# A second group normalisation in the turned layout: scale and shift by partition, and a filter that carries the scale

## The chip, the cores and the metric

The kernel runs on the 8 cores of one Trainium2 chip. Each core computes one image of a batch of 8, and the cores exchange nothing. The metric is device time in microseconds of the slowest core. Engines are called as in the profile: PE (TensorE, with PEld for its weight loads), DVE (VectorE), ACT (ScalarE), POOL (GpSimd) and SP (SyncE, which here only issues DMAs). All data are float32.

## The reference, cut to what matters

The input x is (8, 32, 32, 64). Two convolution layers follow each other; each takes the group-normalised input (32 groups of two channels, over the whole image) and is added to the un-normalised one:

```python
# layer 1: a diffusion solver
g, g1 = relu(bn(dwconv(h, wg))), relu(bn(dwconv(h, wg1)))     # two depthwise 3x3 gates
gy, gx = sobel(h)
Dx, Dy = 1 / (gy * gy / 4 + 1), 1 / (gx * gx / 4 + 1)
for _ in range(5):                                             # five explicit steps
    h = D * (c0 * h0 - 2 * E * h + cm_x * roll(h, 1, axis=2) + cp_x * roll(h, -1, axis=2)
             + cm_y * roll(h, 1, axis=3) + cp_y * roll(h, -1, axis=3)) + D * 2 * DT * fsrc
y = relu(bn(h, out_gamma, out_beta, out_mean, out_var))

# layer 2: a deformable 3x3 convolution of the normalised sum
wi = conv(x, w_offset) + b_offset                              # 27 numbers a pixel
o1, o2, m = split(wi, 3)                                       # offsets in y and x, mask
sampled = (v00 * (1 - dy) * (1 - dx) + v01 * (1 - dy) * dx
           + v10 * dy * (1 - dx) + v11 * dy * dx) * sigmoid(m) # zero outside the image
out = einsum("bkcp,fck->bfp", sampled, filt)

def _gn(v, G=32, eps=1e-05):
    g = v.reshape(B_, H_, W_, G, C_ // G)
    m = jnp.mean(g, axis=(1, 2, 4), keepdims=True)
    s = jnp.var(g, axis=(1, 2, 4), keepdims=True)
    return ((g - m) / jnp.sqrt(s + eps)).reshape(v.shape)

x = x + layer_1(_gn(x))
x = x + layer_2(_gn(x))
```

## The kernel before

**Two layouts.** A core's image is held as `x1`, 128 partitions x 512: a partition is a row (32) of one of four vertical strips, and the 512 columns are 8 pixels by 64 channels. In the turned layout a partition is a channel of an even or an odd pixel column, and the 512 columns are 4 pairs of pixel columns by 128 (strip and row). PE turns one into the other with four 128x128 flips (`flip`, L1213).

**Stages.** The first normalisation and the gates take the first 28 us; the five steps of the solver run to 54 us and end in the turned layout. `normed_output` (L1083) writes the relu of the result, turned, into `squares2`, which has the name `y_T`, and its sum by partition into `out_sum`. Then comes the second normalisation: `turn_back` (L1451) flips `y_T` back, `final_add` (L816) adds it to `x1`, `group_sum` (L1216) makes the sums of each group with a matmul by `ones`, `centre` (L574) subtracts the mean (`xc2`), `squares_of` (L1045) squares, `sum_squares` (L569) reduces to 32 groups, a second `group_sum` adds over the partitions, `variance`, `norm_root` and `scale` (L583, L1050, L589) make the reciprocal of the root with one Newton step and multiply, giving `xn2`. From `xn2` two paths start. `turn` (L1255) flips it, ACT and DVE copy it in three row shifts to `xT` (`turned_main` L1055, `turned_edges` L657), and `offsets` (L1339) convolves. And SP writes it to a DRAM image (`write_side`, L441), from which 32 window reads (`read_sources`, L459; three of four by SP, one by POOL) fetch the `sources` of the eight groups of columns.

**The sampling.** From the offsets DVE and ACT make hat weights (`near_distances_y`, `near_hats_x`, `near_hats_y`), and for each of 8 groups DVE multiplies them out (`product`, L864, pieces w), PE flips (`flip_weights`, fl), ACT copies (`copy_flipped`, fc), and PE sums the window (`sum_pass`, sp). DVE and ACT copy the sums (cm, cs), two groups at a time go through the filter (`filter_pair`, pf), DVE copies the result (`copy_pair`, cy) and PE adds it to the residual (`add_pair`, pa). One piece, `flag` (L836), finds whether any offset reaches outside the window; it waits for a matmul of PE (`mostT`), and the first `add_pair` waits for it.

**What sets the order.** Each engine runs its own list, written out by hand (`DVE_PIECES`, `ACT_PIECES`, `PE_PIECES`, L98 to L116), strictly in that order; semaphores join them. POOL and SP run their code as it stands. `warm<n>` in PE's list stands for n matmuls of no use (`warm_up`, L1310). `FILLS` says which bank a piece of PE fills and which piece empties it.

## Time and profile before

| | |
|---|---|
| Median of 3 runs | 109.93 us (109.75 to 110.13) |
| Profiled execution | 108.97 us, span 107.2 us on its slowest core (spans 106.6 to 107.2) |
| PE matmul, PE weight load | 92.2 us (86%), 77.6 us (72%) |
| DVE | 64.1 us (60%) |
| ACT | 42.7 us (40%) |
| POOL | 15.1 us (14%) |
| Chain that ended last | PE 41%, DVE 31%, ACT 7%, issue 7%, DMA 6% |

Busy time is what an engine's instructions took together, as a share of the span. PE's contains the warming matmuls. The chain is followed back from the last instruction to what released each step; "issue" is time in which nothing that the profile shows was waited for. Times inside the span count from its first instruction.

### The profile page before, as it was taken

The numbers are of one execution on the slowest core, as the hardware profiler recorded it, in microseconds if no ns is written. First come the engines' busy times: TensorE is split into PE (matmuls) and PEld (weight loads), VectorE is DVE, ScalarE is ACT, GpSimd is POOL, SyncE is SP. The second block draws the span as 40 slices with busy tenths as digits, with TensorE's granted clock in tenths as the row PEclk, the third lists the DMA queues.
The fourth block names the chain that finished last, engine by engine and source line by source line (L and its number), as shares of the span: only waits on it lengthen the run. The fifth ranks groups of instructions, "written<-read, shape, count | busy, mean of one in ns | idle before, by whom it ended". The sixth has DMA issues, their size and how long they took to land.

```text
span 107.2 us, 2205 instructions; the slowest of 8 cores (106.6 to 107.2 us)
## 1 busy us (share of the span) xinstructions
PE 92.2 (86%) x856; PEld 77.6 (72%) x856; DVE 64.1 (60%) x136; ACT 42.7 (40%) x87; POOL 15.1 (14%) x29
## 2 busy tenths in 40 slices
PE   6998799999969799999987999959989599999810
PEld 3597568899959688777777788838878388897600
DVE  0166892229879999999835620599991672511320
ACT  5023756494952720000032650372992452560100
POOL 5920200000362510000000008800000000000000
PEclk9999999999999999999999999999999999999997
DMA  2899400000000000000000042984443410000030
GB/s 64 131 251 277 154 7 0 6 0 0 0 0 3 0 6 0 0 0 0 0 6 0 3 98 84 194 220 110 101 105 95 96 36 6 0 0 0 17 83 7
DMA packets 6354, 5.79 MB, mean 54 GB/s; under 512 B 2194, under 2 KB 5608, under 8 KB 6344
## 3 DMA queue, kind: packets, MB, share of 16 engines
q1 hardware_dynamic: 5720, 4.79, 18.1%
q0 software_dynamic: 416, 0.75, 3.0%
q8 instruction: 7, 0.11, 0.4%
q10 hardware_dynamic: 208, 0.10, 0.3%
q14 instruction: 3, 0.02, 0.1%
HBM read 5.01 MB, written 0.63 MB: 53 GB/s over the span
## 4 chain that ended last, share of the span: by engine, by line
PE 41%; DVE 31%; ACT 7%; issue 7%; DMA 6%; SPq 3%; DVEq 0%
PE banks L1211 26%; PE banks L1214 15%; DMA const<-const_in 6%; DVE weights L874 3%; DVE prod L795 2%; DVE prod L777 2%; SPq L483 2%; DVE coef L860 1%; DVE banks L754 1%; DVE xn L598 1%; ACT L1043 1%; DVE prod L801 1%; DVE prod L814 1%; DVE masked L882 1%; ACT squares L1087 1%
## 5 line engine op out<-in xcount | busy, mean ns | idle before, releaser
L1211 PE MATMUL banks<-ones 128*128 128x128 f32 (+1 forms) x96 | 17.1, 329 | 1.1 <-DVE ones L602 1.1
L1211 PEld LDWEIGHTS banks<-ones 128*128 128x128 f32 x96 | 13.4, 212 | 3.6 <-issue 2.4
L1214 PE MATMUL banks<-const,prod 128*128 128x128 f32 x102 | 14.4, 281 | 0.7 <-DVE prod L810 0.6
L1211 PE MATMUL banks<-turned,sources 112*64 112x96 f32 x192 | 12.2, 256 | 2.3 <-DVE both_T L889 1.3
L1211 PEld LDWEIGHTS banks<-turned,sources 112*64 112x64 f32 x192 | 10.8, 136 | 3.9 <-ACT turned L1104 3.4
L1214 PEld LDWEIGHTS banks<-const,prod 128*128 128x128 f32 x102 | 11.0, 142 | 3.2 <-DVE prod L810 0.9
L1104 ACT ACTIVATE turned<-banks 112x384 f32<-112x384 f32 x24 | 10.1, 488 | 6.6 <-PE banks L1214 6.6
L1211 PE MATMUL banks<-conv_w,xT 128*128 128x192 f32 (+2 forms) x60 | 10.6, 337 | 0.0
L1214 PE MATMUL banks<-const,weights 128*112 128x128 f32 x72 | 9.7, 277 | 1.0 <-DVE weights L874 1.0
L1211 PEld LDWEIGHTS banks<-conv_w,xT 128*128 128x128 f32 x60 | 9.9, 190 | 0.9
L874 DVE TENSOR_TENSOR weights<-coef,hats_x 128x1008 f32<-128x1008 f32 (+2 forms) x9 | 9.8, 1084 | 0.3
L1214 PEld LDWEIGHTS banks<-const,weights 128*112 128x112 f32 x72 | 7.7, 133 | 2.3 <-DVE weights L874 1.4
L468 POOL DMA_DIRECT2D sources<-image x8 | 4.5, 600 | 26.9 <-DMA image<-xn 26.9
L1043 ACT ACT_TABLE_LOAD x5 | 6.4, 1283 | 1.3 <-PEq L1754 1.2
L1087 ACT ACTIVATE squares<-banks,bn_shift,bn_scale 128x512 f32<-128x512 f32 x1 | 0.8, 777 | 14.7 <-PE banks L1214 14.7
L1081 ACT ACTIVATE coef_T<-banks 128x512 f32<-128x512 f32 x7 | 4.0, 598 | 3.7 <-PE banks L1214 3.5
L882 DVE COPY masked<-banks 64x384 f32<-64x384 f32 x4 | 2.2, 546 | 4.4 <-PE banks L1211 4.4
L1112 ACT ACTIVATE masked<-banks 128x384 f32<-128x384 f32 x4 | 2.0, 491 | 7.0 <-PE banks L1211 7.0
L1211 PE MATMUL banks<-masked,filt 128*64 128x128 f32 (+1 forms) x48 | 3.5, 277 | 0.5 <-DVE masked L882 0.5
L1060 ACT ACTIVATE xT<-banks 128x496 f32<-128x496 f32 (+1 forms) x6 | 3.1, 589 | 1.7 <-PE banks L1214 1.7
L801 DVE TENSOR_TENSOR prod<-coef,banks 128x504 f32<-128x504 f32 x6 | 3.8, 671 | 0.0
L1211 PEld LDWEIGHTS banks<-xn,const 128*128 128x128 f32 x26 | 3.2, 192 | 0.7 <-issue 0.5
(172 smaller groups left out, 145.0 us busy)
## 6 DMA issues: line engine op xcount, KB each, us to landing
sources<-image SPq DMA_DIRECT2D x24, 84.0 KB
const<-const_in SPq DMA_DIRECT2D x3, 384.0 KB, 6.2
sources<-image POOLq DMA_DIRECT2D x8, 84.0 KB, 3.6
image<-xn SPq DMA_DIRECT2D x4, 64.0 KB, 1.7
off_w<-offw_in SPq DMA_DIRECT2D x1, 202.5 KB, 7.3
const<-const_in SPq DMA_DIRECT2D x1, 192.0 KB, 4.5
filt<-filt_in SPq DMA_DIRECT2D x1, 192.0 KB, 6.6
out_dram<-x1b SPq DMA_DIRECT2D x4, 48.0 KB, 1.7
```

The lines of the kernel that those rows point to most:

```text
L468: engine.dma_start(sources[0:WINDOW, t, b, :, :].rearrange("p k c -> p (k c)"), window)\
L483: sp.dma_start(const[:, a:b], const_in[:, a:b]).then_inc(s_const[i], 16)
L777: ins = dve.tensor_tensor(prod[:, right:right + WC], k[:, TO_RIGHT * WC:(TO_RIGHT + 1) * WC], h, ALU.mult)
L801: dve.tensor_tensor(dst, wc(k[:, i * WC:(i + 1) * WC])[:, :, a:C - 1 + a], wc(h)[:, :, a:C - 1 + a], ALU.mult).then_inc(s_prod, 1)
L874: dve.tensor_tensor(dst, hats_y[:, first:end, :].unsqueeze(3).to_broadcast(shape), hats_x[:, first:end, :].unsqueeze(2).to_broadcast(shape ...
L882: dve.tensor_copy(masked_T[g % MASKED_RING][0:C, THREE:], mid_ps[g % 2]).then_inc(s_mid_sums, 1)
L1043: act.activation(unused[:, i:i + 1], one, after)
L1060: ins = act.activation(*shifted_rows(rows(xT[:, int(what[-1]) - 1, dh, 0:PAIRS * P]), rows(bank(what)), dh), ACT.Copy)
L1081: act.activation(coef_T[:, TURNED_COEF[what], :], bank("t" + what), ACT.Copy).then_inc(s_act, 1)
L1104: act.activation(turned[g % 2][0:WINDOW, c * THREE:(c + 1) * THREE], scratch(c, g)[0:WINDOW, 0:THREE], ACT.Relu)\
L1211: return pe.matmul(dst, lhsT, rhs, start=start, stop=stop, skip_group_check=True)
L1214: return pe.matmul(dst, data, moved, start=start, stop=stop, is_transpose=True, skip_group_check=True)
```

## The change

The second normalisation is computed in the turned layout. The input is turned once, early (`xt`), giving `x_T` and its sums; `y_T + x_T` is the layer's output, turned (`x1_T`). The mean and the mean square come out of two matmuls with a new constant matrix `average`, already one number for each partition, so reciprocal root, scale and shift are 128x1 instructions. The three row shifts are written straight from `x1_T` with scale and shift as operands. The DRAM image holds `xc2`, which is centred and not scaled, and POOL multiplies the filter by the scale. 17 warming matmuls after the last step become 6. POOL's bias of the offsets moves behind its own-factor work, and `flag` moves behind `cm+2` and `cy+0`. The constants grow by one 128x128 matrix, in the part that holds the shifts.

```diff
 DVE_PIECES = """
 ...
-prod2+0 seed3+0 px3+0 py3+0 prod3+0 seed4+0 px4+0 py4+0 prod4+0 rows2+0 final+0 mean2+0 rowsq2+0 var2+0 scale2+0
-edges2+0 hy+0 hx+0 w+0 hy+1 w@0 hx+1 w+1 pos+0 w+2 cm+0
+prod2+0 seed3+0 px3+0 py3+0 prod3+0 seed4+0 px4+0 py4+0 prod4+0 x1T+0 final+0 rows2+0 var2+0 scale2+0
+edges2+0 mean2+0 hy+0 hx+0 w+0 hy+1 w@0 hx+1 w+1 pos+0 w+2 cm+0
 ACT_PIECES = """
 ...
-edgec+0 tF+0 tL+0 tR+0 tC+0 tB+0 tU+0 tO+0 relu+0 squares2+0 root2+0 main2+0 zc+0
+edgec+0 tF+0 tL+0 tR+0 tC+0 tB+0 tU+0 tO+0 xt+0 relu+0 nmean+0 squares2+0 root2+0 main2+0 zc+0
...
         def write_side(engine, s):
-            engine.wait_ge(s_xn2, 1)
+            engine.wait_ge(*emptied("sum2"))
             engine.dma_start(image[3:3 + H, (3 + s * WS) * C:(3 + (s + 1) * WS) * C],
-                             xn2[s * H:(s + 1) * H, :]).then_inc(s_image, 16)
+                             xc2[s * H:(s + 1) * H, :]).then_inc(s_image, 16)
...
         def _(pool):
+            first_own_sums()
             pool.wait_ge(s_offb, 16)
...
-            first_own_sums()
+            pool.wait_ge(s_filt, 16)
+            pool.wait_ge(s_scale, 1)
+            pool.tensor_scalar(filt[:, :, :].rearrange("p k f -> p (k f)"), filt[:, :, :].rearrange("p k f -> p (k f)"),
+                               scale_T, None, ALU.mult).then_inc(s_filt_scaled, 1)
...
+            def turned_output():
+                dve.wait_ge(s_y, 1)
+                dve.wait_ge(*emptied("xt"))
+                dve.tensor_tensor(x1_T[:, :], y_T, x_T[:, :], ALU.add).then_inc(s_x1_T, 1)
+            def variance_of_output():
+                dve.wait_ge(s_full, full("sq2"))
+                dve.tensor_scalar(var_T, bank("sq2")[:, 0:1], GN_EPS, None, ALU.add).then_inc(s_dve, 1)
+            def scale_of_output():
+                dve.wait_ge(s_sd[1], 1)
+                seq(dve.reciprocal(scale_T, scale_T))
+                seq(dve.tensor_tensor(tmp_T, scale_T, scale_T, ALU.mult))
+                seq(dve.scalar_tensor_tensor(tmp_T, tmp_T, -0.5, var_T, ALU.mult, ALU.mult))
+                seq(dve.scalar_tensor_tensor(scale_T, tmp_T, 1.5, scale_T, ALU.add, ALU.mult))
+                dve.wait_ge(*emptied("meanT"))
+                dve.tensor_tensor(shift_T, minus_mean_T, scale_T, ALU.mult).then_inc(s_scale, 1)
+            def edges_of_output():
+                dve.wait_ge(s_scale, 1)
+                for dh in ROW_ORDER:
+                    for parity, slot, to, of in ((slice(0, C), PAIRS - 1, 0, 1), (slice(C, P), 0, 1, 0)):
+                        dst, src = rows(xT[parity, 1, dh, EDGE_T]), rows(x1_T[parity, slot * P:(slot + 1) * P])
+                        n = SIDES - 1
+                        ins = dve.tensor_scalar(*shifted_rows(dst[:, to:to + n, :], src[:, of:of + n, :], dh),
+                                                scale_T[parity, :], shift_T[parity, :], ALU.mult, ALU.add)
+                    ins.then_inc(s_edges_T, 1)
...
+            def minus_mean():
+                act.wait_ge(s_full, full("meanT"))
+                act.activation(minus_mean_T, bank("meanT")[:, 0:1], ACT.Copy, scale=-1.0).then_inc(s_act, 1)
+                act.wait_ge(*emptied("meanT"))
+            def squares_of_output():
+                act.wait_ge(s_x1_T, 1)
+                act.activation(unused_squares[:, :], x1_T[:, :], ACT.Square, bias=minus_mean_T, accum_out=square_sum_T)\
+                   .then_inc(s_square[1], 1)
+            def rows_of_output():
+                act.wait_ge(s_scale, 1)
+                for dh in ROW_ORDER:
+                    act.activation(*shifted_rows(rows(xT[:, 1, dh, 0:PAIRS * P]), rows(x1_T[:, :]), dh), ACT.Identity,
+                                   bias=shift_T, scale=scale_T).then_inc(s_rows_T, 1)
...
+            def mean_T():
+                wait_bank_empty("meanT")
+                pe.wait_ge(*emptied("xt"))
+                mm(bank("meanT")[:, 0:1], M["average"], x_sum_T, True, False)
+                pe.wait_ge(s_y, 1)
+                mm(bank("meanT")[:, 0:1], M["average"], out_sum[:, :], False, True).then_inc(s_full, 1)
+            def variance_T():
+                wait_bank_empty("sq2")
+                pe.wait_ge(s_square[1], 1)
+                mm(bank("sq2")[:, 0:1], M["average"], square_sum_T, True, True).then_inc(s_full, 1)
...
                 if j == 0:
-                    pe.wait_ge(s_filt, 16)
+                    pe.wait_ge(s_filt_scaled, 1)
```

PE's list after the last step, before the change (`squares2` is the turned relu, `row_squares2` the sums of squares by group, `x1` the layer's output, `xn2` its normalised form):

```order
L1214 MATMUL banks<-const,squares2 128x128 [waits y_scaled]
L1211 MATMUL banks<-ones 128x128
L1211 MATMUL banks<-image_sums,ones 128x32 [waits bank_emptied_by_act,row_sums2_ready]
L1211 MATMUL banks<-ones 128x128 x7
L1211 MATMUL banks<-row_squares2,ones 128x32 [waits bank_emptied_by_dve,row_squares2_ready]
L1211 MATMUL banks<-x1,const 32x128 [waits layer_added]
L1211 MATMUL banks<-ones 128x128 x5
L1214 MATMUL banks<-const,xn2 128x128 [waits bank_emptied_by_dve,xn2_ready]
L1211 MATMUL banks<-const,xn2 64x128 [waits bank_emptied_by_act]
L1211 MATMUL banks<-off_bias,const 128x216 [waits bias_of_offsets_ready,offw_in]
```

and after it (`stats_T` holds the sums and results by partition):

```order
L1297 MATMUL banks<-stats_T,const 128x1 [waits bank_emptied_by_act]
L1297 MATMUL banks<-out_sum,const 128x1 [waits y_scaled]
L1300 MATMUL banks<-const,squares2 128x128 [waits y_scaled]
L1297 MATMUL banks<-image_sums,ones 128x32 [waits bank_emptied_by_act,row_sums2_ready]
L1297 MATMUL banks<-out_sums,ones 128x32 x2
L1297 MATMUL banks<-ones 128x128 x2
L1297 MATMUL banks<-stats_T,const 128x1 [waits squares2_ready,bank_emptied_by_act]
L1297 MATMUL banks<-x1,const 32x128 [waits layer_added]
L1297 MATMUL banks<-off_bias,const 128x216 [waits bias_of_offsets_ready,offw_in]
```

The flips of `xn2` and its edge matmuls are gone. The matmul of the squares' sum stands behind `sum2` (`image_sums`, `out_sums`), whose input DVE now makes after `final_add`.

DVE's list where `flag` stands, before (`masked2` is the middle sums of group 2, `both_T` the first filtered pair, L839 and L840 are `flag`):

```order
L874 TENSOR_TENSOR weights0<-coef,hats_x 128x1008 [waits weights_flipped,hats_of_x_ready,hats_of_y_ready]
L839 TENSOR_REDUCE most<-banks 1x1 [waits largest_offsets_in_psum]
L840 TENSOR_SCALAR far_flag<-most 1x1 [waits vector_step]
L882 COPY masked2<-banks 64x384 [waits pass_summed]
L889 COPY both_T<-banks 128x128 [waits pair_of_groups_filtered]
L874 TENSOR_TENSOR weights1<-coef,hats_x 128x1008 [waits weights_flipped,hats_of_x_ready,hats_of_y_ready]
```

and after:

```order
L920 TENSOR_TENSOR weights0<-coef,hats_x 128x1008 [waits weights_flipped,hats_of_x_ready,hats_of_y_ready]
L928 COPY masked2<-banks 64x384 [waits pass_summed]
L935 COPY both_T<-banks 128x128 [waits pair_of_groups_filtered]
L885 TENSOR_REDUCE most<-banks 1x1 [waits largest_offsets_in_psum]
L886 TENSOR_SCALAR far_flag<-most 1x1 [waits vector_step]
L920 TENSOR_TENSOR weights1<-coef,hats_x 128x1008 [waits weights_flipped,hats_of_x_ready,hats_of_y_ready]
```

The two copies stand ahead of `flag`; the next `product` still stands behind it.

POOL's list ahead of its window reads, after the change (before it, L550's addition stood ahead of the first of the own sums and there was no L554):

```order
L524 TENSOR_TENSOR own_sums<-gates 128x384 [waits bank_emptied_by_act]
L530 TENSOR_TENSOR own_sums<-own_sums 128x384 [waits own_sums_by_step]
L534 TENSOR_TENSOR coef<-own_sums,d_arr 128x512 [waits d_copied,bank_emptied_by_dve]
L550 TENSOR_TENSOR off_bias<-const,off_b 128x216 [waits const_in4,offb_in]
L554 TENSOR_SCALAR filt<-filt,stats_T 128x384 [waits scale_and_shift_ready,filt_in]
L478 DMA sources<-image 112x1x192 [waits image_borders_cleared,image_written] x8
```

L554 waits for the same semaphore as DVE's edge instructions and ACT's row instructions, and POOL's reads are queued behind it.

## Rows read from the trace of the kernel before

**Rows 1.** Chain that ended last: start us, us, what.
```profile
53.88 0.88 ACT squares L1087 x2
```

**Rows 2.** Timeline after the last step: start, us, engine, line, operation, idle.
```profile
55.50 0.69 DVE L819 TENSOR_TENSOR x<-banks,x 128x512 f32<-128x512 f32 x1 [0.46 <-PE banks L1214]
...
58.51 0.41 PE L1211 MATMUL banks<-row_squares,ones 128*128 128x32 f32 x2 [0.59 <-DVE row_squares L556]
...
59.44 0.35 DVE L594 RECIPROCAL grstd<-grstd 128x32 f32<-128x32 f32 x1 [0.29 <-ACT grstd L1053]
...
62.95 3.50 PEld L1211 LDWEIGHTS banks<-off_w,xT 128*128 128x128 f32 x30
```

**Rows 3.** Timeline, PE's weight loads of sums and of warming matmuls.
```profile
55.64 0.53 PEld L1211 LDWEIGHTS banks<-out_sums,ones 128*128 128x128 f32 x4
56.08 1.64 PEld L1211 LDWEIGHTS banks<-ones 128*128 128x128 f32 x14
```

**Rows 4.** Groups by line and shape: count, busy us, mean ns of one.
```profile
L1087 ACT ACTIVATE squares<-banks,bn_shift,bn_scale 128x512 f32<-128x512 f32 x1 | 0.8, 778 | 14.7 <-PE banks L1214 14.7
L1173 ACT ACTIVATE unused<-scalars 128x1 f32<-128x1 f32 x1 | 0.2, 203 | 0.0
L567 DVE TENSOR_SCALAR out_sums<-const,out_sum 128x64 f32<-128x64 f32 x1 | 0.3, 254 | 1.7 <-ACT squares L1087 1.7
```

**Rows 5.** Timeline, first and last of five DVE operations, each behind the one before.
```profile
7.46 0.17 DVE L612 RECIPROCAL bn_scale<-bn_scale 128x3 f32<-128x3 f32 x1
...
8.25 0.16 DVE L616 TENSOR_TENSOR bn_scale<-bn_scale,taps 128x3 f32<-128x3 f32 x1
```

**Rows 6.** Timeline, two POOL operations and a small one of DVE.
```profile
2.40 3.32 POOL L532 MEMSET xT<- 128x3840 f32 x1
5.10 0.90 DVE L604 TENSOR_SCALAR taps<-taps 128x3 f32<-128x3 f32 x1 [4.09 <-DMA taps<-taps_in]
...
28.18 1.00 POOL L514 TENSOR_TENSOR own_sums<-gates 128x384 f32<-128x384 f32 x1 [15.08 <-ACT gates L1067]
```

**Rows 7.** Timeline, writes and window reads, the first pass and the fourth group's flips.
```profile
61.23 1.70 SPq L444 DMA_DIRECT2D image<-xn  x4
65.23 2.50 SPq L468 DMA_DIRECT2D sources<-image  x3
72.39 1.53 PE L1211 MATMUL banks<-turned,sources 112*64 112x96 f32 x24 [0.87 <-ACT turned L1104]
78.14 1.20 PE L1214 MATMUL banks<-const,weights 128*112 128x128 f32 x9 [0.35 <-DVE weights L874]
```

**Rows 8.** Tile sources: from a DMA's issue to its landing.
```profile
DMA to landing us min/median/max: 2.7/3.7/4.4
```

**Rows 9.** Timeline around the flag.
```profile
83.32 0.38 PE L1211 MATMUL banks<-const,off_most 128*1 128x128 f32 x2
83.73 0.28 DVE L839 TENSOR_REDUCE most<-banks 1x1 f32<-1x128 f32 x1 [3.07 <-PE banks L1211]
84.78 1.19 DVE L874 TENSOR_TENSOR weights<-coef,hats_x 128x1008 f32<-128x1008 f32 x1
85.00 1.50 PE L1211 MATMUL banks<-turned,sources 112*64 112x96 f32 x24 [1.30 <-DVE both_T L889]
```

**Rows 10.** Timeline, POOL's bias and DVE's differences at 12 us.
```profile
12.50 0.60 POOL L539 TENSOR_TENSOR off_bias<-const,off_b 128x216 f32<-128x216 f32 x1 [6.53 <-DMA off_b<-offb_in]
12.76 0.76 DVE L654 TENSOR_TENSOR c<-xn 128x384 f32<-128x384 f32 x1
13.44 0.55 DVE L655 TENSOR_TENSOR force<-xn 128x384 f32<-128x384 f32 x1
```

**Rows 11.** Timeline, PE before its first own sums of the solver.
```profile
37.42 0.66 PE L1214 MATMUL banks<-const,prod 128*128 128x128 f32 x4 [0.63 <-DVE prod L810]
```

**Rows 12.** Waits of DVE, a constant's DMA.
```profile
DVE shift_w L636 <- DMA const<-const_in: 0.8, 1, 0.8
```

**Rows 13.** Stretches: length, busy by engine, granted clock, DMA share, GB/s.
```profile
70.00:72.00 2.00, 0.87 (x7) 0.62 (x6) 1.83 (x5) 1.93 (x5) 0.00 (x0) 1.00 0.82 230
```

More of the change, by code:

```diff
@@ L110 @@
 PE_PIECES = """
-sum1+0 sq1+0 biasm+0 warm3+0 turn+0 gx+0 gy+0 conv0a+0 conv0b+0 conv1a+0 conv0+0 conv1b+0 conv1+0 edge+0 fF+0 fL+0 own+0
+sum1+0 sq1+0 biasm+0 warm3+0 turn+0 gx+0 gy+0 conv0a+0 conv0b+0 conv1a+0 conv0+0 conv1b+0 conv1+0 edge+0 xt+0 fF+0 fL+0 own+0
 stx0+0 fR+0 fC+0 fB+0 sty0+0 fU+0 sto0+0 fO+0 stf1+0 stx1+0 sty1+0 sto1+0 stf2+0 stx2+0 sty2+0 sto2+0 stf3+0 stx3+0
-sty3+0 sto3+0 stf4+0 stx4+0 sty4+0 sto4+0 warm2+0 back+0 warm1+0 sum2+0 warm7+0 sq2+0 yb+0 warm5+0 turn2+0 warm2+0 off+0 offb+0
+sty3+0 sto3+0 stf4+0 stx4+0 sty4+0 sto4+0 warm2+0 meanT+0 back+0 sum2+0 warm2+0 sq2+0 yb+0 warm2+0 off+0 offb+0
 latew8+0 fl0+0 fl1+0 fl2+0 sp+0 fl0+1 fl1+1 fl2+1 fl0+2 fl1+2 fl2+2 sp+1 fl0+3 fl1+3 fl2+3 sp+2 pf+0
@@ L206, in build_program @@
         xn = sb("xn", [P, WC])
-        xn2 = sb("xn2", [P, WC])
+        x_T = sb("x_T", [P, WC])
+        x1_T = sb("x1_T", [P, WC])
+        unused_squares = sb("unused_squares", [P, WC])
+        stats_T = sb("stats_T", [P, 8])
+        x_sum_T, minus_mean_T, square_sum_T, var_T, scale_T, tmp_T, shift_T = (stats_T[:, i:i + 1] for i in range(7))
         xT = sb("xT", [P, 2, 3, SLOTS * P])
@@ L966, in _ @@
                 elif name == "var2":
-                    variance(2)
+                    variance_of_output()
                 elif name == "scale1":
@@ L970, in _ @@
                 elif name == "scale2":
-                    scale(2, grouped(xn2[:, :])).then_inc(s_xn2, 1)
-                elif name in ("edges1", "edges2"):
+                    scale_of_output()
+                elif name == "edges2":
+                    edges_of_output()
+                elif name == "edges1":
                     turned_edges(name)
@@ L1293, in first_gradient_y, with spread @@
                 mm(dst[:, inner], M["diff"], sum_x, stop=True).then_inc(s_full, 1)
-            def spread(dst, moved, w3, width, first, last, stop):
+            def spread(dst, moved, w3, width, first, last, stop, flipped=False):
                 by_col = lambda a: a.rearrange("p (w c) -> p w c", c=width)
@@ L1344, in offsets @@
                 for i, dh in enumerate(ROW_ORDER):
-                    moved_rows(2, i)
-                    ins = spread(dst, xT[:, 1, dh, :], off_w[:, dh, :], OFFS, first, last, i == 2)
+                    pe.wait_ge(s_edges_T, i + 1)
+                    pe.wait_ge(s_rows_T, i + 1)
+                    ins = spread(dst, xT[:, 1, dh, :], off_w[:, dh, :], OFFS, first, last, i == 2, True)
                 ins.then_inc(s_full, 1)
@@ L1449, in step_own, with turn_input @@
                 ins.then_inc(s_h, 1)
+            def turn_input():
+                wait_bank_empty("xt")
+                pe.wait_ge(s_xn, 1)
+                for j in range(PAIRS):
+                    ins = flip(pair(bank("xt"), PAIRS - 1 - j), pair(x1[:, :], j), eye, j == 0)
+                ins.then_inc(s_full, 1)
+            def mean_T():
[8 more added lines that the diff above has]
+                mm(bank("sq2")[:, 0:1], M["average"], square_sum_T, True, True).then_inc(s_full, 1)
             def turn_back():
```

66 lines of the change are left out of this document (46 added, 20 removed).

## The prediction

> **What bounds the kernel now.** I read the spans of the cores first: 106.6 to 107.2 us, with granted clocks of 0.983 to 0.995, so no core needs an explanation of its own, and the slowest one can be read for all. The share table names PE with 86%, but many of its matmuls only keep it warm, so the share says little. The chain of waits says more: between the last step of the solver and the convolution of the offsets the work runs through one engine at a time. In the timeline of that stretch the reader sees the relu ending at 53.88 + 0.88 = 54.76 [rows 1], the sum of the layer starting at 55.50, the matmul of the squares at 58.51, the reciprocal at 59.44, and PE's weight loads for the offsets at 62.95 [rows 2]. From 54.76 to 62.95 are 8.19 us, all serial. Behind it the sampling keeps PE, DVE and ACT busy in turn. There the view of PE's waits has one large entry, 1.30 us before the pass at 85.00 [rows 9], and the window reads by DMA run under all of it. So the change is worth what it takes off the 8.19 us, less what the window reads hold back, plus what the move of `flag` does to the 1.30 us.
>
> **The normalisation, step by step.** I start at 54.76 on the clock of the profiled execution.
>
> Mean and squares. PE's matmul of `out_sum` costs what the two-pass matmul at 58.51 costs, 0.41 [rows 2], ACT's copy of one column 0.20 [rows 4], and two hand-overs some 0.1: 55.50. DVE's addition for `x1_T` is a 128x512 addition of 0.69 like the one in [rows 2], and ends at 55.49 beside it. The squares with their accumulator are like the relu with its own, 0.88 [rows 1]: 56.40. Before, the squares came out at about 57.7.
>
> The queue on PE. Their matmul could start at 56.4, but it does not. PE's order has `sum2` ahead of it, and DVE makes its input after `final_add`. The turn-back stands behind the mean's matmul, two weight loads of 0.53 / 4 = 0.13 [rows 3], so `final_add` moves from 55.50 to 55.76 and ends at 56.45; `out_sums` (0.25 [rows 4], its start overlapping a little) gives 56.65. `sum2` is three matmuls, six weight loads of 0.13, 0.79. Two warming matmuls are four loads of 1.64 / 14 = 0.117 [rows 3], 0.47. Then 0.41 for the matmul itself: 56.65 + 0.79 + 0.47 + 0.41 = 58.32. Against 58.51 + 0.41 = 58.92 that is only 0.60 earlier. Some 1.5 us of the possible gain stays in this queue.
>
> Scale and shift. `var2` on one column 0.16, the root 0.20 [rows 4], three hand-overs 0.1: the reciprocal starts at 58.78. The five operations by partition are like the five on 128x3, from 7.46 to 8.25 + 0.16, 0.95 [rows 5]: scale and shift are ready at 59.73. Before, four operations and the 128x512 multiplication ended at 61.2, and a flip of four matmuls and a bank copy came behind. Now ACT's first row instruction reads SBUF and carries scale and bias; the nearest row is the relu with both, 0.78 [rows 4], up to 60.55. The second and third, at the same price, stay ahead of PE, which takes 3.50 / 3 = 1.17 for a shift [rows 2]. Edges are shorter, see next. The table of the sigmoid is loaded behind the rows, at about 62 to 63.5, before the offsets are in the bank at 64.2. PE's other work until then (blocks of the layer, two warmings, bias, some 1.8 us from 58.3) just fits. So the loads for the offsets start at 60.55 at the best, 2.40 earlier than 62.95.
>
> **Edges, POOL and the image.** The same semaphore that frees ACT's rows frees DVE's six edge instructions and POOL's multiplication of the filter. No row has a DVE instruction with one SBUF input of 96 columns; 0.16 [rows 5] and 0.25 [rows 4] bound it, and I take 0.2 for the first two and 0.17 in the pitch of the others. For POOL's 128x384 the addition of that size costs 1.00 [rows 6], and at the rate of the fill, 3.32 / 3840, it would be 0.33; with one input I take 0.7. During the fill a DVE instruction on three columns took 0.90 [rows 6] where its like take 0.17 [rows 5]: it ended after the fill did, at 5.72. So I expect that DVE's first edge instruction runs, then POOL's goes, and DVE waits 0.7 for it. The first edge pair is then ready at 59.73 + 0.04 + 0.4 + 0.7 = 60.87, after ACT's row, and the gain falls from 2.40 to 2.10. From below the wait is 0, from above 1.0.
>
> The Trainium skill, page "SBUF — State Buffer", section "Who interferes with whom", has this as a rule: a DVE instruction in a two-port mode and a GpSimd instruction exclude each other, the second one waiting for the whole of the first. By it the gain here is 2.10 or less; without it, 2.40. The 0.90 us agree with it.
>
> The centred image comes last on DVE: 59.73 + 1.1 for the first pair with the wait + 0.7 for the other four + 0.69 = 62.2, where the write used to start at 61.23 [rows 7]; it is about 1.0 later (0.3 without POOL's wait). It is queued behind six instructions, and the window reads of both queues behind it. The second of SP's reads started at 65.23, three in 2.50, so the third, the last of the first group, at 66.06 [rows 7]; it landed 2.7 to 4.4 later, 3.7 in the middle [rows 8]: at 69.8. With 1.0 more: 70.8 (69.1 to 71.5). The first pass, at 72.39, waited for ACT's copy [rows 7]; by 2.10 earlier it wants to start at 70.3. It will be 0.5 late, 0 to 1.2. PE has 0.35 to 0.5 to spare before the flips at 78.14, where it waited for DVE's product [rows 7], and DVE needs the first pass's sums only some 0.5 after their end. So I count 0.1 lost, from 0 to 0.8. The later groups' reads come 0.83 x 3 = 2.5 us apart and the passes 3 to 4 us apart, so they are not late.
>
> **The flag.** DVE sat 3.07 us idle until 83.73 for the matmul at 83.32, with both copies that the pass at 85.00 needs queued behind it [rows 9]. Now they run at about 81 and 82.5. The pass can start right behind that matmul, at 83.6. But the product after `flag` still waits for it: 83.73 + 0.39 = 84.12, and 1.19 more, 85.31; PE wants it at 85.2 and used to start its flips at 86.6. So 1.25 us stay, from 1.0 to 1.4. From there to the end PE is nearly without a pause, so it is not given back.
>
> **Small parts.** POOL's bias addition stood at 12.50 beside DVE's differences: 0.76 for the first and 0.55 for the second of the same size [rows 10]. It moves to about 38 us, and 0.2 on the path comes off (0 to 0.2). `xt` adds four flips, some 0.45 us of PE, at 31 us; it goes into the 0.63 that PE waited before 37.42 [rows 11], and would cost up to 0.2 if that cover is short. ACT's turned copy lies in its long idle time before the relu. The constants' DMA held DVE by 0.8 us at 10 us [rows 12]; the part that grew by 64 KB is issued behind it, so nothing, or at the 230 GB/s of [rows 13] up to 0.3. The filter is scaled by 61, needed at about 77.
>
> **The sum.** -2.10 + 0.10 - 1.25 - 0.20 = -3.45. The profiled execution took 108.97 (span 107.2 and 1.8 around it) and becomes 105.5; the median is 109.93, 0.96 above it, and I keep the difference: 106.5 us.
>
> **Rivals.** First, nothing collides: POOL's multiplication falls beside DVE's edges at no cost and the reads come in time. Then it is -2.40 - 1.25 - 0.20, with 0.2 more if the small operations overlap better: 105.9 to 106.1. For it speaks that the operations are short; against it the 0.90 us. Second, the window reads become the bound: if POOL's operation takes 1.0 and the reads of a group land at their slowest, the first pass starts at 71.8, and 1.1 of the gain is lost beyond the cover, about 107.5. For it speaks that the DMA share is 0.82 at 70 to 72 [rows 13]. Third, the flag's 1.25 is not paid, because the chain then meets DVE's product or ACT's copies: 107.7. Fourth, the other side: PE's clock. 17 warming matmuls become 6, and PE now waits around 56 and 60. If the granted clock fell to 1.2 GHz at 60.5, the 3.50 of loads for the offsets would take twice that, and the block matmuls and first flips another 1 us: -3.45 + 4.5 = +1.1, 111.0. It decides from about 3.5 us of PE work at the low level on. Against it: between 70 and 72 PE was busy for 0.87 of 2.00 us and kept 1.00 [rows 13], and I count no stretch after 54.8 with less. The Trainium skill, "TensorE: Matmul & The Clock Gate", section "Part 1: The HAM clock gate", says that an idle engine is throttled to 1.2 GHz and that activity releases it; that would be this rival.
>
> **Chances.** Forecast 0.50, first rival 0.20, window reads 0.18, flag 0.04, clock 0.04; 0.04 is left for a gain that vanishes. A difference of 0.3%, 0.33 us, is about what can be told from none. Faster 0.92, the same 0.03, slower 0.05. The range: down to -4.6 (gain 2.6, flag 1.4, bias 0.2, and 0.4 for matmuls whose loads run ahead), up to -2.0 (0.8 for the reads, 0.3 for the constants, 0.2 for `xt`, 0.15 for the bias), so 105.3 to 107.9.
>
> **What would show it.** Squares' matmul near 57.9 behind `sum2` and warmings, with its input ready 1.5 us before; scale ready near 59.7; an edge instruction of DVE or POOL's multiplication stretched; the image written near 62.2; the first pass waiting for DMA; no wait of 1.30 before the fourth pass. I am wrong if the write comes so late that all passes wait, if `x1_T` and the mean are not ready together, or if the clock leaves 1.00 after 55.

## The result

| | before | after |
|---|---|---|
| Median, runs | 109.97 us, 10 runs (109.52 to 110.15) | 110.94 us, 10 runs (110.12 to 111.45) |
| Ratio | | 1.0083 (1.0058 to 1.0108) |
| Profiled execution | 108.97 us, span 107.2 | 110.12 us, span 108.3 |
| Spans of the eight cores | 106.6 to 107.2 | 103.6 to 108.3 |

The change makes the kernel 0.8% slower. The forecast was 106.5 us (105.3 to 107.9), with 0.92 on faster: it is wrong in sign. The time is that of the rival on PE's clock (111.0), which had a chance of 0.04.

The first view of after already shows where. The cores of before had clocks of 0.983 to 0.995; these are the cores of after, with span and mean granted clock:

```profile
core 0: 103.6 us, clock 0.981
core 1: 108.3 us, clock 0.939
core 2: 107.1 us, clock 0.961
core 3: 107.0 us, clock 0.968
core 4: 108.1 us, clock 0.939
core 5: 108.2 us, clock 0.934
core 6: 105.1 us, clock 0.980
core 7: 106.2 us, clock 0.948
```

Core 0 shows the change with the clock held: 103.6 in place of 106.9. Core 6 holds it too; its 105.1 is in part a relu that ends 1.32 us later than on core 0 (55.30 against 53.98). The other six run the same program and span up to 4.7 us more than core 0; the three longest spans have the three lowest clocks. The 0.981 of core 0 is no fall during work: what it lacks of 1.00 lies at the end of the span, when PE has nothing left to do (0.50 from 100 us on). From the page of after (slowest core, 40 slices of the span, granted clock in tenths):

```profile
PEclk9999999999999999999996799965599999999995
```

A slice is 2.71 us, and this is core 1. There are two falls, at slices 22 and 23 (56.9 to 62.3 us) and 27 to 29 (70.4 to 78.5 us); before, every slice but the last read 9. The windows of core 1 place them (length, PE's busy time, instructions, granted clock, DMA share, GB/s):

```profile
55.00:56.00 1.00, 0.88 (x6) 1.00 0.00 0
56.00:57.00 1.00, 0.11 (x1) 1.00 0.00 0
57.00:58.00 1.00, 1.00 (x8) 0.83 0.02 8
58.00:59.00 1.00, 1.00 (x10) 0.50 0.00 0
59.00:60.00 1.00, 1.00 (x24) 0.50 0.00 0
60.00:61.00 1.00, 1.00 (x11) 0.50 0.00 0
61.00:62.00 1.00, 1.00 (x10) 0.96 0.00 0
...
70.00:71.00 1.00, 0.00 (x0) 1.00 0.90 208
71.00:72.00 1.00, 0.00 (x0) 0.66 0.82 191
72.00:73.00 1.00, 0.15 (x2) 0.50 0.80 253
73.00:74.00 1.00, 1.00 (x12) 0.50 0.69 199
```

0.50 is 1.2 GHz, 1.00 is 2.4 GHz. The first fall comes behind a microsecond with 0.11 of work, the second within two microseconds with none. Both gaps are waits in PE's timeline of core 1 (start, us, instructions, idle before and what ended it), which also shows what the low level costs:

```profile
56.89 0.41 PE L1297 MATMUL banks<-image_sums,ones 128*128 128x32 f32 x2 [0.94 <-DVE out_sums L581]
...
58.86 1.51 PE L1297 MATMUL banks<-x,const 128*32 128x128 f32 x24
...
61.58 3.47 PE L1297 MATMUL banks<-off_w,xT 128*128 128x54 f32 x30
...
72.85 2.79 PE L1297 MATMUL banks<-turned,sources 112*64 112x96 f32 x24 [2.89 <-DMA sources<-image]
75.58 3.41 PE L1300 MATMUL banks<-const,weights 128*112 128x128 f32 x18
```

The same places on core 0, where the clock stayed at 1.00 until PE's last work:

```profile
55.94 0.41 PE L1297 MATMUL banks<-image_sums,ones 128*128 128x32 f32 x2 [0.95 <-DVE out_sums L581]
...
57.16 0.28 PE L1297 MATMUL banks<-stats_T,const 128*128 128x1 f32 x2
57.37 0.86 PE L1297 MATMUL banks<-x,const 128*32 128x128 f32 x24
...
59.84 3.55 PE L1297 MATMUL banks<-off_w,xT 128*128 128x54 f32 x30 [0.59 <-DVE xT L642]
...
70.34 1.50 PE L1297 MATMUL banks<-turned,sources 112*64 112x96 f32 x24 [2.04 <-issue]
```

The 24 block matmuls take 1.51 in place of 0.86, the first pass 2.79 in place of 1.50. The offsets' matmuls are spared on core 1 (3.47): the clock is back by 62. The reader should see too that the gaps are there on both cores, 0.95 and 2.04 us on core 0; there the clock held. At the first place all eight cores wait 0.94 or 0.95 us, and five fall behind it (1, 2, 4, 5 and 7). At the second place four fall (1, 3, 4 and 5).

### The profile page after: what moved, and what is told of

It is laid out like the page before. It is cut to its first block, busy times and chain, and to the rows that moved or that the text cites. A ratio compares the mean times of both kernels' runs of the same rounds, so it can differ in the third digit from the quotient of the medians.

```text
span 108.3 us, 2172 instructions; the slowest of 8 cores (103.6 to 108.3 us)
## 1 busy us (share of the span) xinstructions
PE 92.8 (86%) x834; PEld 78.9 (73%) x834; DVE 64.9 (60%) x139; ACT 44.4 (41%) x91; POOL 16.4 (15%) x30
## 3 DMA queue, kind: packets, MB, share of 16 engines
q1 hardware_dynamic: 5720, 4.86, 16.5%
## 4 chain that ended last, share of the span: by engine, by line
PE 44%; DVE 23%; DMA 11%; SPq 6%; ACT 5%; issue 5%; DVEq 0%
PE banks L1297 26%; PE banks L1300 18%; DMA const<-const_in 6%; DMA sources<-image 4%; SPq L493 3%; DVE prod L841 2%; DVE prod L823 2%; DMA image<-xc 2%; SPq L478 2%; DVE xT L642 1%; DVE banks L800 1%; ACT L1093 1%; DVE prod L847 1%; DVE prod L860 1%; SPq L454 1%
## 5 line engine op out<-in xcount | busy, mean ns | idle before, releaser
L1297 PE MATMUL banks<-turned,sources 112*64 112x96 f32 x192 | 13.5, 271 | 3.0 <-DMA sources<-image 2.9
L1297 PE MATMUL banks<-ones 128*128 128x128 f32 (+1 forms) x74 | 14.8, 355 | 1.1 <-DVE ones L648 1.1
L1297 PEld LDWEIGHTS banks<-turned,sources 112*64 112x64 f32 x192 | 12.0, 147 | 4.6 <-issue 3.9
L1297 PEld LDWEIGHTS banks<-ones 128*128 128x128 f32 x74 | 11.3, 227 | 3.6 <-issue 2.5
L1300 PE MATMUL banks<-const,weights 128*112 128x128 f32 x72 | 10.7, 301 | 0.6 <-DVE weights L920 0.6
L1300 PEld LDWEIGHTS banks<-const,weights 128*112 128x112 f32 x72 | 8.9, 148 | 1.8 <-DVE weights L920 1.1
L554 POOL TENSOR_SCALAR filt<-filt,stats_T 128x384 f32<-128x384 f32 x1 | 1.3, 1288 | 22.0 <-DVE stats_T L633 22.0
L524 POOL TENSOR_TENSOR own_sums<-gates 128x384 f32<-128x384 f32 x1 | 1.0, 1002 | 22.5 <-ACT gates L1141 22.5
```

Of the source, the lines that this page charges most:

```text
L1297: return pe.matmul(dst, lhsT, rhs, start=start, stop=stop, skip_group_check=True)
L1300: return pe.matmul(dst, data, moved, start=start, stop=stop, is_transpose=True, skip_group_check=True)
```

## The time in four parts

To compare runs core by core I take four times from each core's timeline: from the end of the relu (ACT's squares instruction, start plus 0.78) to the start of the offsets' matmuls, to the start of the image's write and to the start of the first pass; and from there to the end of the span. On core 0 the relu of after ends at 53.20 + 0.78 = 53.98, and the image's write starts at 62.21:

```profile
53.20 0.78 ACT L1161 ACTIVATE squares<-banks,bn_shift,bn_scale 128x512 f32<-128x512 f32 x1 [14.16 <-PE banks L1300]
...
62.21 1.71 SPq L454 DMA_DIRECT2D image<-xc  x4
```

and 59.84 - 53.98 = 5.86, 62.21 - 53.98 = 8.23, 70.34 - 53.98 = 16.36, 103.6 - 70.34 = 33.26. All kernels of this study, each beside before in its own set of runs; the ratio is over the runs, the other columns come from one profiled execution each:

| kernel | ratio (interval) | offsets | write | first pass | rest | spans |
|---|---|---|---|---|---|---|
| before | 1 | 8.47 | 6.57 | 17.73 | 34.5-34.8 | 106.6-107.2 |
| after, core 0 | | 5.86 | 8.23 | 16.36 | 33.3 | 103.6 |
| after, other cores | 1.0083 | 5.86-7.66 | 8.23-9.33 | 16.4-18.7 | 33.2-36.1 | 105.1-108.3 |
| warm_both | 0.9728 (0.9700-0.9756) | 5.86 | 8.23 | 16.3-17.6 | 33.0-33.6 | 103.0-104.9 |
| mean_early | 0.9795 (0.9765-0.9825) | 5.88-7.68 | 3.64-4.17 | 15.2-17.6 | 33.3-34.0 | 102.4-105.6 |
| flag_only | 0.9883 (0.9857-0.9909) | 8.46 | 6.57 | 17.73 | 33.4-34.0 | 105.4-106.3 |
| warm_first | 1.0011 (0.9972-1.0051) | 5.86 | 8.23 | 17.1-18.4 | 34.3-36.2 | 105.7-108.5 |
| warm_second | 0.9852 (0.9772-0.9932) | 5.86-7.64 | 8.22-9.30 | 16.5-19.3 | 32.8-34.0 | 103.2-106.8 |
| combo1 | 0.9665 (0.9595-0.9735) | 5.89 | 3.64 | 15.45 | 33.7-35.7 | 103.2-105.4 |
| before_warm | 1.0044 (1.0027-1.0062) | 8.46 | 6.56 | 18.57 | 34.6-35.3 | 107.9-108.7 |
| combo3 | 0.9716 (0.9674-0.9757) | 5.89 | 3.64 | 16.32 | 33.4-34.1 | 103.4-104.6 |
| combo4 | 0.9578 (0.9558-0.9599) | 5.22 | 4.26 | 15.35 | 33.1-33.6 | 102.3-103.4 |
| combo2 | 0.9647 (0.9608-0.9686) | 5.22 | 4.26 | 14.5-15.2 | 33.4-35.1 | 102.6-105.0 |

Two more, few_warm and pool_late, are told below by their medians.

## The experiments

Theory C: the loss is the clock, because the change took warming matmuls away and added waits of PE. Rival D: the late window reads are the whole loss. Rival P: warming matmuls only stand in the way.

**Warm both gaps (warm_both).** After, with more warming matmuls in the two gaps.

```diff
-warm2+0 meanT+0 back+0 sum2+0 warm2+0 sq2+0 yb+0 warm2+0 off+0 offb+0
+warm2+0 meanT+0 back+0 warm4+0 sum2+0 warm2+0 sq2+0 yb+0 warm5+0 off+0 offb+0
-latew8+0 fl0+0 fl1+0 fl2+0 sp+0
+latew8+0 fl0+0 fl1+0 fl2+0 latew8+0 sp+0
```

> The changed kernel with 15 warming matmuls more, in the places where its TensorE waits: 4 ahead of sum2, 3 more ahead of the offsets, 8 ahead of the first pass. Theory C (the lost gain is TensorE's clock, which falls after these waits): every core keeps a granted clock of 0.98 or more, as core 0 of the changed kernel's profile did (0.981, span 103.6), spans of 103.5 to 104.5, time 106 to 107, ratio to before 0.965 to 0.975. Rival D (the late window reads are the whole loss): the clock rises but the first pass still waits for its sources, spans stay near 107, ratio 1.00 to 1.01. Rival P (matmuls of no use delay the work behind them more than they give back): clock 0.98 but ratio above 1.00.

106.63 us, ratio 0.9728. In the profiled execution all cores have 0.981 to 0.984, and none falls before 98 us; of the three other executions one has a core at 0.973 (108.87 us), the rest are at 0.979 or more. Core 1 in the same places:

```profile
56.00:58.00 2.00, 1.95 (x29) 1.00 0.01 4
...
70.00:72.00 2.00, 0.93 (x16) 1.00 0.84 231
```

15 more matmuls of no use make the kernel 3.5% faster than after (0.9728 / 1.0083), and with the clock held the change is worth 2.7% against before. Rival D falls as the whole cause: the write is as late as in after (8.23). Rival P falls too, as the ratio is below 1.

**The means ahead of the variance (mean_early).** The image leaves early, the clock is not helped in the first gap.

```diff
-x1T+0 final+0 rows2+0 var2+0 scale2+0
-edges2+0 mean2+0 hy+0
+x1T+0 final+0 rows2+0 mean2+0 var2+0 scale2+0
+edges2+0 hy+0
```

> The changed kernel with mean2 (the centring, on whose end the image's write waits) ahead of var2 instead of behind the edges. The write should start near 57.8 instead of 62.2 to 64.2. Theory C with D as its cause for the second fall: the wait of 2.0 to 2.9 us ahead of the first pass goes, and with it the second fall of the clock (the one after 70 us); the first fall at 57 to 61 us stays on some cores. Spans 103 to 106, ratio 0.965 to 0.985. Theory C alone, with falls whatever the reads do: ratio above 0.99, a second fall still in most cores. If the reads cost nothing: no change against the changed kernel, 1.005 to 1.011.

107.37 us, 0.9795. The write starts 3.64 after the relu, and the pass waits for ACT, as before [rows 7]. Core 1:

```profile
68.80 1.37 PE L1297 MATMUL banks<-turned,sources 112*64 112x96 f32 x22 [0.88 <-ACT turned L1178]
```

In the profiled execution no core falls later than 64 us any more; cores 0, 4 and 6 still fall between 56 and 58, and for those the offsets start 6.65 to 7.68 after the relu in place of 5.88. So the late image is what opens the second gap. The first fall has another cause.

**The flag alone in the kernel before (flag_only).**

```diff
-most+0 w+4 flag+0 cm+2 cy+0 w+5
+most+0 w+4 cm+2 cy+0 flag+0 w+5
```

> The kernel before with flag moved behind cm+2 and cy+0 alone. The prediction's step: 1.25 us (1.0 to 1.4), ratio 0.987 to 0.991, and the wait of 1.30 us before the fourth pass gone. Rival (the gain is given back behind the pass, at DVE's product or ACT's copies): ratio 0.997 to 1.000 with that wait gone.

108.16 us, 0.9883: 1.28 us. On core 3 `copy_pair` now comes first, at 82.64, `flag` waits only 1.13 (3.07 before, [rows 9]), and the fourth pass starts at 83.96 without its wait of 1.30:

```profile
82.64 0.29 DVE L889 COPY both_T<-banks 128x128 f32<-128x128 f32 x1 [0.92 <-PE banks L1211]
84.07 0.28 DVE L839 TENSOR_REDUCE most<-banks 1x1 f32<-1x128 f32 x1 [1.13 <-PE banks L1211]
...
83.96 1.53 PE L1211 MATMUL banks<-turned,sources 112*64 112x96 f32 x24
```

**The kernel before with fewer warmings (few_warm).** Before, with the warmings after the last step cut from 17 to 6, as in after.

```diff
-warm2+0 back+0 warm1+0 sum2+0 warm7+0 sq2+0 yb+0 warm5+0 turn2+0 warm2+0 off+0 offb+0
+warm2+0 back+0 sum2+0 warm2+0 sq2+0 yb+0 turn2+0 warm2+0 off+0 offb+0
```

> The kernel before with the warming matmuls after the last step cut from 17 to 6, as the change has it, and nothing else. Theory C: the granted clock falls on most cores between 56 and 64 us and comes back, some 4 us at the low level, ratio 1.008 to 1.025. Rival (the warming matmuls of before were not needed, and the fall has to do with the new order): clocks of 0.98 or more on all cores, ratio 0.997 to 1.002.

116.29 us beside 109.42 for before: 6.3% slower (116.29 / 109.42), with nothing else of the change in it. All eight cores fall. Core 0:

```profile
58.29 0.41 PE L1211 MATMUL banks<-row_squares,ones 128*128 128x32 f32 x2 [1.77 <-DVE row_squares L556]
...
61.04 1.11 PE L1214 MATMUL banks<-const,xn 128*128 128x128 f32 x4 [1.55 <-DVE xn L598]
...
64.45 6.53 PE L1211 MATMUL banks<-off_w,xT 128*128 128x54 f32 x30
```

Behind the first wait, 1.77, core 0 still has 1.00; in the second, 1.55, it falls (0.63 at 60 to 61) and stays at 0.50 from 61 to 77. Here the offsets' matmuls themselves fall under the low level, 6.53 in place of 3.47. This is what the warmings of before were for. The loss is far above the 0.8 to 2.5% that I expected, and it belongs to two cores: in the profiled execution cores 0 and 6 have spans of 114.5 and 114.2, the other six 108.6 to 110.3, where before has 106.6 to 107.2.

**Each set of warmings alone (warm_first, warm_second).** The first or the second half of the diff of warm_both.

> The kernel after, with seven more warming matmuls in the first gap alone (four ahead of the sum of the outputs, three more ahead of the offset convolution), none ahead of the first pass. Theory C (TensorE's clock): the clock stays at the high level from the activation to the first pass on every core (granted 0.98 to 1.00 at 56 to 64 us), and the second fall, behind the idle stretch ahead of the first pass, stays on the cores whose image reads land late: ratio to the kernel before between 0.975 and 0.990, with the slowest cores at 0.95 to 0.97 granted. Rival D (the late source reads are the loss, not the clock): no change against the kernel after, ratio 1.005 to 1.010. Rival F (the first fall alone is what makes the image late and so the second fall): both falls are gone, ratio 0.972 to 0.976, as with both sets of warmings.

> The kernel after, with eight warming matmuls more ahead of the first pass alone. Theory C: the first fall stays (granted 0.50 at about 58 to 61 us on four or more cores), costs those cores 1 to 1.5 us, and the second is gone if the warmings lie close enough to the pass: ratio 0.978 to 0.995. Where a core's image comes late by the first fall, the warmings end before its sources land, and a second fall can stay there. Rival F: the first fall drags the second behind it, the warmings don't help, ratio 1.000 to 1.010. Rival D: 1.005 to 1.010.

warm_first: 110.33 us, 1.0011, better than after but outside what any of the three theories gave. The first fall is gone: the windows from 56 to 64 have 1.00, and the offsets start at 5.86 on all eight. But the second fall is now on all eight, where after has it on cores 1, 3, 4 and 5. PE comes to the wait for the sources as early as the cores of after without a first fall, and the gap is 2.8 to 4.1 us. The write is no later than there (8.23), but the sources land later still: POOL's reads take 3.8 to 4.3 us from issue to landing by core (medians), in after 2.9 to 3.9. Why they do was not tested. The slowest core, 7:

```profile
70.00:72.00 2.00, 0.00 (x0) 0.98 0.92 167
72.00:74.00 2.00, 0.86 (x10) 0.50 0.83 235
```

warm_second: 108.53 us, 0.9852. No core falls ahead of the pass, which takes 1.50 to 1.53 on all eight; five still start their offsets late, up to 7.64, by the first fall. So the first set takes 0.7% off after, the second 2.3%, both together 3.5%. That this is more than the sum is not shown, as the interval of warm_second alone is 0.8% to either side. Rival F (the first fall brings the second) is refuted by warm_first.

**GpSimd's multiplication behind its reads (pool_late).**

```diff
+            for part in range(len(SOURCE_PARTS)):
+                read_sources(pool, part, range(POOL_BAND, BANDS), s_source_pool)
             pool.wait_ge(s_filt, 16)
             pool.wait_ge(s_scale, 1)
             pool.tensor_scalar(...).then_inc(s_filt_scaled, 1)
-            for part in range(len(SOURCE_PARTS)):
-                read_sources(pool, part, range(POOL_BAND, BANDS), s_source_pool)
```

> The kernel after, with GpSimd's scaling of the filter moved behind its source reads, so that nothing of GpSimd's runs beside VectorE's scaling of the image. Theory S (the two engines share a port, so that VectorE's 64-partition pieces and GpSimd's piece delay one another): VectorE's six pieces take 1.2 to 1.8 us instead of 2.58, the first piece 0.2 instead of 0.32, the offset convolution starts up to 0.3 us earlier and the image's write goes out 0.7 to 1.0 us earlier. Theory A (the pieces are slow by themselves, since they alternate between halves of the partitions and take their scalars from a tile): six pieces still take 2.1 us or more, and the write moves by at most 0.4 us. Time: under either the clock still falls, ratio 0.995 to 1.010; by S up to 0.01 lower where the earlier write shortens the idle stretch ahead of the first pass.

110.47 us beside 109.98; the clock falls as in after. The question was that of the pieces. DVE's six scaled edges on core 0 of after, with POOL's instruction beside them, and then on core 0 of this run (duration ns, least, middle, most):

```profile
L642 DVE TENSOR_SCALAR xT<-x_T,stats_T x6: 322/346/626, 58.9 to 61.1; 64x93 f32<-64x93 f32 x4, 64x96 f32<-64x96 f32 x2
```

```profile
L642 DVE TENSOR_SCALAR xT<-x_T,stats_T x6: 320/333/347, 60.5 to 62.3; 64x93 f32<-64x93 f32 x4, 64x96 f32<-64x96 f32 x2
```

The six together take 2.12 in place of 2.58. POOL beside them costs 0.46, and the pieces are slow by themselves, 0.33 each. The write starts 7.78 after the relu in place of 8.23, 0.45 earlier, on the cores without a fall: theory A, with a part of S.

**All that was found, with one set or both (combo1, combo3).** combo1 is mean_early with the first set and pool_late; combo3 has the second set too.

> The kernel after with three edits: the means of the second normalisation taken ahead of the variance (image write early), the seven more warming matmuls of the first gap, GpSimd's scaling behind its source reads. Theory C: no core falls (0.98 or more on all), the first pass waits for ScalarE's turned weights and not for the sources, and the time is 105.6 to 106.6 us for a before of 109.5, ratio 0.965 to 0.974. Rival P (moving the image write early puts 0.4 us of mean work ahead of the scale, and that is a loss once the clock holds): slower than with both sets of warmings by 0.3 us or more, ratio 0.975 to 0.980.

> The kernel after with both sets of warmings, the means taken ahead of the variance and GpSimd's scaling behind its source reads. Theory C: every core at 0.975 or more, core 7 too, which fell to 0.961 without the second set; 105.3 to 106.2 us for a before of 109.5 to 110.0, ratio 0.960 to 0.968. Rival P (the second set of warmings stands in the way of the first pass once the image is early, since the pass then waits for ScalarE alone): slower than without it, ratio 0.968 to 0.975.

combo1: 106.55 us, 0.9665. combo3: 106.65 us, 0.9716. Both miss in part what theory C expected: combo1 has the ratio, but not every core at 0.98, and combo3 has every core at 0.975 or more, but a ratio in the range of rival P. In the profile of combo1 one core of eight, 7, falls ahead of the pass (2.73 us for its matmuls, span 105.4), and three of its four executions have a core at 0.965 or less; combo3 has none below 0.976 in six. The eight warmings delay the first pass by 16.32 - 15.45 = 0.87. So the second set is an insurance that costs about what it saves here; the intervals overlap, and these runs do not part the two.

**The control (before_warm).** The second set in the kernel before.

> The kernel before with eight warming matmuls more ahead of its first pass and nothing of the change: the control for the warmings. Theory C: the kernel before holds the high level already (0.983 to 0.995 by core), so there is nothing to give back: ratio 0.995 to 1.003. Rival W (more warming matmuls help any version, by whatever way, and what both sets of warmings brought says nothing of the change): ratio 0.975 to 0.990.

110.49 us, 1.0044: slower by 0.4%. Expected was 0.995 to 1.003; the miss is small and has the same cause, the pass starts 18.57 after the relu in place of 17.73. Rival W is refuted: warmings alone don't help a kernel whose clock holds.

**Two matmuls exchanged (combo4, combo2).** combo4 is combo3 with the squares' matmul ahead of `sum2`, and with the means behind the scale and ahead of the edges. combo2 is combo4 without the second set.

```diff
-warm2+0 meanT+0 back+0 sum2+0 warm2+0 sq2+0 yb+0 warm2+0 off+0 offb+0
+warm2+0 meanT+0 back+0 warm4+0 sq2+0 sum2+0 yb+0 warm5+0 off+0 offb+0
-x1T+0 final+0 rows2+0 var2+0 scale2+0
-edges2+0 mean2+0 hy+0
+x1T+0 final+0 rows2+0 var2+0 scale2+0
+mean2+0 edges2+0 hy+0
```

> As the run before it, with the sum of the squares now multiplied ahead of the sum of the outputs, and the means taken behind the scale and ahead of the turned pieces that VectorE scales. Theory Q (the scale waited for PE's order, not for its data: the matmul on the squares stands behind one that waits 0.95 us for the output sums): the reciprocal starts about 1.0 us earlier, the scale is ready 3.7 to 3.9 us after the activation's end in place of 4.8, the offset convolution starts 0.3 to 0.8 us earlier since VectorE's subtraction of 0.69 us now stands in front of the first piece; ratio 0.955 to 0.963. Rival P2 (what it saves ahead of the offset convolution it loses in front of VectorE's pieces): within 0.3% of the run before it.

> The run called combo4 without the eight warming matmuls ahead of the first pass. Theory C: with the image written early the idle time ahead of the first pass is about 2.0 us in two pieces (2.1 on the run with the first set of warmings alone, where one core of eight still fell), and some cores fall in some executions: the median is 105.3 to 106.3 us for a before of 109.5 to 110.0, ratio 0.959 to 0.968, with a wider spread than combo4. Rival W2 (the eight warmings only stand in the way of the first pass, as they did in the kernel before, where they cost 0.44%): faster than combo4, ratio 0.952 to 0.956, all cores at 0.98 or more.

combo4: 105.20 us (105.15 to 105.58), 0.9578: the fastest kernel here, 4.2% under before. Core 1, relu ending at 54.21:

```profile
56.07 0.35 PE L1297 MATMUL banks<-stats_T,const 128*128 128x1 f32 x2
...
59.43 3.47 PE L1297 MATMUL banks<-off_w,xT 128*128 128x54 f32 x30
...
69.56 1.53 PE L1297 MATMUL banks<-turned,sources 112*64 112x96 f32 x24
```

and on DVE:

```profile
56.89 0.17 DVE L628 RECIPROCAL stats_T<-stats_T 128x1 f32<-128x1 f32 x1 [0.27 <-ACT stats_T L1217]
```

The reciprocal starts 2.68 after the relu, against 3.92 in after (57.90 on core 0) and 3.95 in combo3 (58.28 on its core 1). That is 1.24 gained on after, of which `centre` ahead of the edges takes back 0.6: the offsets start at 5.22 in place of 5.86 (5.89 in combo3). Theory Q holds.

combo2: 106.53 us (105.58 to 107.91), 0.9647. Six cores have 0.979 to 0.992 and start the pass 14.49 after the relu, 0.86 sooner than combo4. Cores 4 and 5 start it at 15.2 and end 1.1 and 1.3 us after the slowest of the six. Their sources land late: POOL's reads take 5.3 and 5.4 us (medians), on the other six 3.7 to 4.0. Core 5 falls in that wait (its pass takes 2.44). Core 4 does not, its windows have 1.00 throughout the sampling, and its PE ends only 0.24 us later after the relu than that of core 0 (43.77 against 43.53): the rest of its loss is in the output's writes, issued over 6.15 us in place of 3.21. Two lines of core 0 and then the same two of core 4:

```profile
DMA to landing us min/median/max: 2.6/4.0/4.3
96.20 3.21 SPq L442 DMA_DIRECT2D out_dram<-x1b  x6
...
DMA to landing us min/median/max: 2.4/5.3/5.6
96.36 6.15 SPq L442 DMA_DIRECT2D out_dram<-x1b  x6
```

The first of each is that of the tile `sources`. Five of combo2's six executions have a core at 0.963 to 0.966, and none of combo4's five has one below 0.978. The slowest core decides, so the 0.86 is not earned, and the second set pays for itself here. Rival W2 falls.

## Why the prediction was wrong, by its own steps

**The step that failed: the clock.** I gave it 0.04 on the ground that PE was busy for 0.87 of 2.00 us at 70 to 72 and kept 1.00 [rows 13], and that I counted "no stretch after 54.8 with less". Neither ground held for the changed kernel. Between 55 and 57 core 1 of after was busy for 0.88 + 0.11 = 0.99 of 2.00, more than the stretch that I took as safe, and fell. And at 70 to 72 it was busy for 0.00, after my own step had said that the pass would wait for its sources; what I counted was the kernel before. I had the parts for seeing both gaps: 11 warmings fewer, an input of `sum2` that comes at 56.65, and a late image. I never laid PE's list out against the time with them. The Trainium skill, "TensorE: Matmul & The Clock Gate", section "Part 1: The HAM clock gate", has the direction, an idle engine is throttled and activity releases it, and the traces agree: 0.50 behind the gaps, 1.00 on all cores with the gaps filled.

The price of the rival came out near the median (111.0 against 110.94), but not by its working. It had one fall, on the offsets' loads, with 3.5 us for them and 1 more behind. In the profiled execution there are two. The first makes the offsets start 0.8 to 1.8 us later (6.65 to 7.66 in place of 5.86); on cores 1 and 4 it ends before them, on 2, 5 and 7 it reaches into them, 4.10 to 4.45 in place of 3.55. The second costs 2.79 - 1.50 = 1.29 in the pass on core 1 and 3.41 - 2.48 = 0.93 in the flips behind it (2.48 in the run with both sets, core 4). That other parts added up to nearly the same time is luck.

**The window reads, under-sized.** The write was forecast 1.0 later and is 8.23 - 6.57 = 1.66 later. The edges take 2.58 where I had about 1.8 with the wait (six pieces of 0.33, not 0.17), and POOL's multiplication 1.29 where I had 0.7. With the clock held, the pass is ready 15.23 after the relu (mean_early, cores without a fall) and starts at 16.36 on core 0 of after: 1.1 late in place of 0.5. In warm_both it starts at 16.3 to 17.6. That rival had 0.18 and was half true, for it also opened the second gap. The term of the sum, 0.10 for the reads, was mis-sized as well. On core 0 the span behind the relu shrinks by 52.49 - 49.62 = 2.87 (106.9 - 54.41 and 103.6 - 53.98), where the offsets gained 2.61 and the flag 1.28: by difference the reads cost 2.61 + 1.28 - 2.87 = 1.02.

**POOL and DVE.** POOL's instruction ran from 59.03 for 1.29 beside the edges on core 0, and the first edge pair was ready at 59.73, 0.9 behind the scale; I had 1.14. The Trainium skill, "SBUF — State Buffer", section "Who interferes with whom", lets the second of the two engines wait for the whole instruction of the first, when DVE runs in a two-port mode. No wait of that length is here: the longest piece is 0.626 in place of 0.347, and all six together grew by 0.46, against the 1.29 of POOL's instruction. POOL's own took no longer beside them (1.29) than later, in pool_late (1.32 on core 0). In which mode the pieces ran, no run shows. The measurement decides.

**What held.** The queue on PE: the squares' matmul ended 3.56 after the relu by the forecast, at 57.44 - 54.06 = 3.38 on core 0 (here, as in the prediction, from the end of both of ACT's instructions). Scale and shift ready at 4.97, measured 58.84 - 54.06 = 4.78. The offsets' start 2.40 or 2.10 earlier, measured 8.47 - 5.86 = 2.61. The flag 1.25, measured 1.28 alone. The sum of -3.45 looks like the 106.9 to 103.6 of core 0, -3.3, but 0.43 of that is a relu that ends earlier there (53.98 against 54.41); behind the relu it is 2.87, and 2.66 on core 6, where the sum had 3.25 without POOL's bias. warm_both as a whole has 109.42 x (1 - 0.9728) = 2.98. That the sum came this near with the clock held is in part luck: the better start of the offsets paid for some of the worse reads. POOL's bias (0.2) can't be told: the relu's end differs by 1.4 us between the cores of one execution (53.45 to 54.86 in warm_both). `xt` and the constants' DMA were not measured apart.

**Still open.** Why cores 0, 3 and 6 of after kept their clock at a first gap of 0.94 or 0.95 us, and the other five fell behind the same gap, is not settled. Which cores fall changes from one execution to the next (in each of the ten of after, six or more of the eight have less than 0.975), and I have no run that isolates it. What is shown is that filling the gaps removes the falls and the loss, and that removing fillers from the kernel before brings falls and a larger loss.

## What to carry to other kernels

Before you count the gain of a shorter serial chain, lay the matrix engine's list out against time, gaps included: a chain that becomes shorter elsewhere, with its fillers taken out, is a chain with gaps, and the falls to 1.2 GHz that followed gave back more than the chain gained (3.5% against 2.7%). When a scaled operand is freed from a write, look at which instruction is queued ahead of the transfer; 1.7 us of lateness at the write cost more than 1 us at the first use. And a matmul whose input is ready should not be queued behind one whose input is not: exchanging two took 1.2 us off the scale, and 0.6 off the start of the offsets once `centre` had its place.

## What the runs showed of the hardware

- The low level can cost more than the idle time ahead of it: behind a gap of 0.95 us core 2 of after starts its offsets at 7.31 in place of 5.86 and takes 4.44 in place of 3.55 for them, 2.3 us in all. On core 1 the matmuls behind the two gaps are 1.76 times (1.51 / 0.86) and 1.86 times (2.79 / 1.50) as long.
- Eleven warming matmuls fewer in the kernel before cost 6.9 us (116.29 - 109.42) on the slowest core, the largest effect of any edit here.
- The same program with the same gaps falls on some cores and not on others. In the first pass of after core 5 falls with a wait of 2.05 us ahead of it (2.36 for the matmuls), cores 0 and 6 do not with 2.04 and 2.09 (1.50). Core 3 of after was busy for 0.00 of 2.00 us at 70 to 72 and still had 1.00 there (0.69 at 72 to 74); core 1, idle for the same two microseconds, had 0.83. Core 3:

```profile
70.00:72.00 2.00, 0.00 (x0) 1.00 0.81 182
```

- A DVE multiply-and-add with scalars from a tile on 64 partitions by 93 to 96 columns takes 0.33 us, twice the 0.16 of a 128x1 instruction.
- POOL takes 1.29 us for a multiplication of 128x384 by one scalar a partition beside DVE's edges, more than the 1.00 of its addition of two tiles of that size [rows 6]. Where it runs later, it takes 1.32 to 2.28 on the cores of pool_late and 1.77 to 1.79 on those of combo4; what stretches it there was not tested.
